# A graph layer's output, computed group by group inside the edge loop

### What is the reference?

```python
h = jnp.maximum(_layernorm(x, axis=-1), 0.0)
agg_src = jax.ops.segment_sum(h[src], dst, num_segments=6250)
agg_edge = jax.ops.segment_sum(edge_attr_128, dst, num_segments=6250)
g = jnp.concatenate([h, agg_src, agg_edge], axis=1)
out = x + jax.nn.relu(g @ W.T + b)
```

### What was edited?

The nodes are taken in 13 groups of four tiles. Once the loop is two steps past the last step that can add to a group, the group is finished there: PE makes the transposed negative of `h` with three accumulating bf16 matmuls of the parts against `minus_eye` (before: one fp32 transpose of `h`), ScalarE copies it out with scale -1, and in the last four subs of the step PE does one tile per sub, with three accumulating fp32 products (own, edges, sources). DVE adds the bias and then does the relu and the residual, in the second sub of the next step. Eleven groups are finished so; the last two (tiles 44 to 48) come after the loop. `x` is loaded again into `h` itself, a quarter in each of steps 1 to 4, and the outputs are stored during the loop. A further condition on the input chooses the other, general path where the nodes of the edges run behind an even spread by too much; `minus_eye` has a buffer of its own.

```diff
+GROUPS = [(t, min(t + FB, NT)) for t in range(0, NT, FB)]
+STEP_NODES = SPS * SUB * N // E
+LAST_STEP = [-(-(t1 * P + EARLY_NODES) // STEP_NODES) - 1 for t0, t1 in GROUPS]
+FINISHED_IN = [i + 2 for i in LAST_STEP if i + 2 < STEPS]
+LATE = len(FINISHED_IN)
+XCH = ((0, 12), (12, 24), (24, 36), (36, NT))
...
 # sync, in the loop over subs
+                    if n % SPS == 3:
+                        i = n // SPS
+                        if 1 <= i <= len(XCH):
+                            load_x(i - 1)
+                        if i - 2 in FINISHED_IN:
+                            store(FINISHED_IN.index(i - 2))
...
 # scalar
+            def copy_turned(g):
+
+                act.wait_ge(turned, g + 1)
+                w = (GROUPS[g][1] - GROUPS[g][0]) * F
+                act.activation(staged_tiles(g), turn_bank(g)[:, 0:w].rearrange("p (t f) -> p t f", f=F), ACT.Copy, scale=-1.0
+                               ).then_inc(turn_copied, 1)
...
 # vector
+            def finish(g):
...
+                dve.wait_ge(group_done, g + 1)
+                dve.tensor_tensor(s, sum_bank(g)[0:rows, 0:(t1 - t0) * F].rearrange("p (t f) -> p t f", f=F),
+                                  b_all[0:rows, :].unsqueeze(1).to_broadcast([rows, t1 - t0, F]), ALU.add).then_inc(group_read, 1)
+                dve.wait_ge(group_read, g + 1)
...
+                dve.scalar_tensor_tensor(out=hg, in0=s, scalar=0.0, in1=hg, op0=ALU.max, op1=ALU.add).then_inc(out_ready, 1)
...
-                    if i % 2 == 1:
-                        own_term(i // 2)
+                        if p == 1 and i - 1 in FINISHED_IN:
+                            finish(FINISHED_IN.index(i - 1))
...
 # tensor
-                    last = pe.transpose(turn_ps[:, k * P:(k + 1) * P], staged[:, k, :], ident[:, :])
+                    for m in range(PARTS):
+                        last = pe.matmul(turn_bank(g)[:, k * P:(k + 1) * P], parts[:, t0 + k, m, :], minus_eye[:, :],
+                                         start=m == 0, stop=m == PARTS - 1)
...
+            def finish_tile(g, k):
+
+                t0, t1 = GROUPS[g]
+                if k == 0:
+                    pe.wait_ge(turn_copied, g + 1)
+                if k < t1 - t0:
+                    t, rows = t0 + k, in_use(t0 + k)
+                    o = sum_bank(g)[0:rows, k * F:(k + 1) * F]
+                    pe.matmul(o, staged_tiles(g)[:, k, 0:rows], wt[:, 0, :], start=True, stop=False)
+                    pe.matmul(o, acc[:, 0, t * P:t * P + rows], wt[:, 2, :], start=False, stop=False)
+                    last = pe.matmul(o, acc[:, 1, t * P:t * P + rows], wt[:, 1, :], start=False, stop=True)
...
                         last.then_inc(subs_done, 1)
-                        if p == 1 and i % 2 == 0:
-                            turn_rows(i // 2)
-                        if p == 1 and i % 2 == 1:
-                            own_product(i // 2)
+                        if i in FINISHED_IN:
+                            g = FINISHED_IN.index(i)
+                            if p == 0:
+                                pe.wait_ge(apply_added, LAST_STEP[g] + 1)
+                                pe.wait_ge(subs_added, SPS * (LAST_STEP[g] + 1))
+                                turn(g)
+                            if p >= SPS - FB:
+                                finish_tile(g, p - (SPS - FB))
                 open_apply(STEPS - 1)
+                for g in range(LATE, len(GROUPS)):
+                    turn(g)
                 apply(STEPS - 1, 0, NT * PARTS)
...
-            for g, (t0, t1) in enumerate(groups):
-                if g >= 4:
-                    pe.wait_ge(last_sum, g - 3)
-                for t in range(t0, t1):
...
-                    pe.matmul(o, acc[:, 0, t * P:t * P + rows], wt[:, 2, :], start=True, stop=False)
-                    last = pe.matmul(o, acc[:, 1, t * P:t * P + rows], wt[:, 1, :], start=False, stop=True)
-                last.then_inc(last_done, 1)
+                for g in range(LATE, len(GROUPS)):
+                    for t in range(FB):
+                        finish_tile(g, t)
```

More of the change, by code:

```diff
@@ L63 @@
 GATHERS = GATHER0[STEPS]
-TURNS = 13
 assert SUBS * SUB == TAIL0
@@ L87 @@
 CHOTS = 5
-TURN = 4
-assert TURN * TURNS >= NT
+EARLY_NODES = 80
+TURNED_AT = 2
 APPLY_FROM, APPLY_TO = 2, (SPS - 1) * J
@@ L105 @@
 FB = 4
[L106 to L110, removed]
+GROUPS = [(t, min(t + FB, NT)) for t in range(0, NT, FB)]
[3 more added lines that the diff above has]
+LATE = len(FINISHED_IN)
+assert len(set(FINISHED_IN)) == LATE and LATE == len(GROUPS) - 2 and SPS * SUB * N % E == 0
+XCH = ((0, 12), (12, 24), (24, 36), (36, NT))
 def gnn_program(nc, x, src, dst, edge, W, b, out):
@@ L129, in gnn_program @@
         parts = sb("parts", [P, NT, PARTS, F], BF16)
-        staged = sb("staged", [P, TURN, F], FP32)
+        staged = sb("staged", [P, FB + 1, F], FP32)
+        minus_eye = sb("minus_eye", [P, P], BF16)
         counts_flat = sb("counts", [P, 2 * HI * CB], BF16)
@@ L144, in gnn_program @@
         gaps = sb("gaps", [ROWS, TPR], FP32)
-        offs_far = sb("offs_far", [1, 2, STEPS], FP32)
+        offs_far = sb("offs_far", [1, 3, STEPS], FP32)
         ident = sb("ident", [P, P], FP32)
@@ L176, in gnn_program @@
         tile_base = lent[0:1, 4 * ROW:4 * ROW + TPR * ROWS].bitcast(I32)
-        minus_eye = gathered[:, 0, 0, 0:P]
         offs = gathered[:, 1, :, :].rearrange("p j f -> p (j f)").bitcast(FP32)[0:1, 0:TPR * ROWS].rearrange("a (i t) -> a i t", t=SPS * J)
@@ L210, in gnn_program @@
         minus_ready = sem("minus_ready")
-        staged_ready, turned, turn_copied = sem("staged_ready"), sem("turned"), sem("turn_copied")
-        own_done, own_ready = sem("own_done"), sem("own_ready")
+        turned, turn_copied = sem("turned"), sem("turn_copied")
+        group_done, group_read, out_ready, stored = (sem(n) for n in ("group_done", "group_read", "out_ready", "stored"))
         h_stored = sem("h_stored")
@@ L236, in gnn_program @@
         g_dve = sem("g_dve")
-        x_back = [sem(f"x_back{c}") for c in range(2)]
-        last_done, last_sum, last_out, out_ready, stored = (sem(n) for n in ("last_done", "last_sum", "last_out", "out_ready", "stored"))
+        x_back = [sem(f"x_back{c}") for c in range(len(XCH))]
         def in_use(r):
@@ L260, in gnn_program, with turn_bank, sum_bank, staged_tiles @@
         g_zero = g_zero[0:1, :]
[L263 to L276, removed]
+        def turn_bank(g):
+            return turn_ps[:, :] if g < LATE else count_ps[:, g - LATE, :]
+        def sum_bank(g):
+            return turn_ps[:, :] if g < LATE else count_ps[:, g - LATE + 2, :]
+        def staged_tiles(g):
+            at = 0 if g <= LATE else FB
+            return staged[:, at:at + GROUPS[g][1] - GROUPS[g][0], :]
         def top(v):
@@ L345, in _, with load_x, store @@
             general = sp.value_load(flag[0:1, 0:1], min_val=0, max_val=1)
[L346 to L351, removed]
+            def load_x(c):
+                t0, t1 = XCH[c]
+                if t1 < NT:
+                    sp.dma_start(h[:, t0:t1, :], x_tiles(x, t0, t1)).then_inc(x_back[c], 16)
+                else:
+                    sp.dma_start(h[:, t0:NT - 1, :], x_tiles(x, t0, NT - 1)).then_inc(x_back[c], 16)
+                    sp.dma_start(h[0:NLAST, NT - 1, :], x[(NT - 1) * P:N, :]).then_inc(x_back[c], 16)
+            def store(g):
+                t0, t1 = GROUPS[g]
+                sp.wait_ge(out_ready, g + 1)
+                if t1 < NT:
+                    sp.dma_start(x_tiles(out, t0, t1), h[:, t0:t1, :]).then_inc(stored, 16)
+                else:
+                    assert t1 - t0 == 1
+                    sp.dma_start(out[t0 * P:N, :], h[0:NLAST, t0, :]).then_inc(stored, 16)
             with sp.If(general):
@@ L363, in _ @@
                             load(step, v * GSTEPS + step, g_in[k])
-                sp.wait_ge(sums_ready, 1)
-                x_loads(X1[1], x_back[0])
-                x_loads(X2[1], x_back[1])
+                for c in range(len(XCH)):
+                    load_x(c)
+                for g in range(len(GROUPS)):
+                    store(g)
             with sp.Else():
@@ L376, in _ @@
                         load_indices(n // SPS + 1)
[L377 to L380, removed]
-            for g, (t0, t1) in enumerate(groups):
[L384 to L390, removed]
+                    if n % SPS == 3:
[4 more added lines that the diff above has]
+                            store(FINISHED_IN.index(i - 2))
+                for g, f in enumerate(FINISHED_IN):
+                    if f + 2 >= STEPS:
+                        store(g)
+                for g in range(LATE, len(GROUPS)):
+                    store(g)
+            sp.wait_ge(stored, 16 * len(GROUPS))
         @block.gpsimd
@@ L480, in copy_wt @@
                 act.wait_ge(eye, 2)
-                act.activation(minus_eye, ident[:, :], ACT.Copy, scale=-1.0).then_inc(minus_ready, 1)
```

(89 more changed lines are left out.)

### What does the profiler show before the change?

One profiled execution on the slowest core, in us unless ns is written; L12 is line 12 of the kernel. 1 busy time (PEld: TensorE's weight loads), 2 busy tenths in 40 slices (PEclk: granted clock), 3 DMA queues, 4 the chain that ended last, 5 costly groups with the idle time before them and its releaser, 6 DMA issues.

```text
span 681.0 us, 22507 instructions
## 1 busy us (share of the span) xinstructions
PE 603.6 (89%) x7838; PEld 548.6 (81%) x7838; DVE 394.8 (58%) x1484; ACT 310.9 (46%) x444; POOL 460.0 (68%) x473
## 2 busy tenths in 40 slices
PE   0674999999999999999989999999999998989996
PEld 0233898898888888889889888888888987888896
DVE  8855536636656466565564665646646556366346
ACT  2992534535345444454453544535445444344300
POOL 7303777777777777777777777777777777777500
PEclk9986579999999999999999999999999999899999
DMA  9247556656656666666665665566656656556654
GB/s 246 53 139 248 145 148 176 176 155 175 178 159 170 166 176 177 157 178 161 172 176 157 177 175 161 168 162 176 179 157 174 163 171 176 140 173 176 169 135 134
DMA packets 81662, 113.26 MB, mean 166 GB/s; under 512 B 23607, under 2 KB 53407, under 8 KB 81547
## 3 DMA queue, kind: packets, MB, share of 16 engines
q1 hardware_dynamic: 59173, 65.85, 32.7%
q0 software_dynamic: 21904, 44.88, 25.5%
q10 hardware_dynamic: 470, 1.06, 0.6%
HBM read 103.75 MB, written 8.00 MB: 164 GB/s over the span
## 4 chain that ended last, share of the span: by engine, by line
POOL 56%; issue 19%; PE 13%; ACT 5%; DMA 4%; DVE 2%; DVEq 1%; POOLq 0%; SPq 0%; ACTq 0%
POOL gathered L452 56%; PE apply_ps L1014 4%; ACT h L494 2%; PE win_ps L981 2%; DMA gathered<-h_table,gather_idx 2%; PE count_ps L1071 2%; PE count_ps L1072 2%; DMA h<-x 1%; PE count_ps L999 1%; ACT parts L497 1%; PE win_ps L987 1%; PE count_ps L861 1%; DMA h_table<-parts 1%; ACT counts L550 1%; ACT parts L478 0%
## 5 line engine op out<-in xcount | busy, mean ns | idle before, releaser
L452 POOL DMA_INDIRECT gathered<-h_table,gather_idx x455 | 440.0, 967 | 168.6 <-issue 166.5
L550 ACT CAST counts<-count_ps 128x600 f32 (+1 forms) x325 | 231.1, 711 | 319.8 <-PE count_ps L999 307.0
L1014 PE MATMUL apply_ps<-counts,parts 128*128 128x140 bf16 (+1 forms) x3822 | 293.9, 216 | 16.1 <-DVE acc L761 6.4
L1014 PEld LDWEIGHTS apply_ps<-counts,parts 128*128 128x128 bf16 x3822 | 246.5, 100 | 43.0 <-issue 15.5
L981 PE MATMUL win_ps<-hot,edge_rows 128*128 128x64 f32 x1560 | 256.2, 281 | 7.7 <-DMA edge_rows<-edge_attr 7.7
L981 PEld LDWEIGHTS win_ps<-hot,edge_rows 128*128 128x128 f32 x1560 | 219.7, 198 | 11.0 <-issue 7.9
L776 DVE TENSOR_TENSOR counts<-counts,count_ps 128x50 f32 x299 | 112.3, 376 | 185.1 <-ACT counts L550 168.0
L999 PE MATMUL count_ps<-hot_code,hot_lo 128*128 128x325 bf16 x650 | 148.8, 311 | 16.9 <-DVE counts L776 14.6
L743 DVE TENSOR_SCALAR hot_code<-iota_h,code_t 128x650 bf16<-128x650 f16 x325 | 132.7, 408 | 0.1
L742 DVE TENSOR_SCALAR hot_lo<-iota_h,lo_t 128x128 bf16<-128x128 f16 x325 | 87.8, 270 | 3.0 <-PE count_ps L999 3.0
L987 PE MATMUL win_ps<-hot,gathered 128*128 128x64 bf16 x1365 | 78.5, 194 | 3.4 <-DMA gathered<-h_table,gather_idx 3.3
(11 more groups left out here) (104 smaller groups left out, 204.5 us busy)
## 6 DMA issues: line engine op xcount, KB each, us to landing
edge_rows<-edge_attr SPq DMA_DIRECT2D x156, 320.0 KB
gathered<-h_table,gather_idx POOLq DMA_INDIRECT x455
h_table<-parts SPq DMA_DIRECT2D x5, 768.0 KB
out<-h SPq DMA_DIRECT2D x12, 256.0 KB
h<-x SPq DMA_DIRECT2D x5, 512.0 KB, 9.8
edge_rows<-x SPq DMA_DIRECT2D x1, 768.0 KB, 5.4
h_table<-parts SPq DMA_DIRECT2D x1, 576.0 KB
edge_rows<-x SPq DMA_DIRECT2D x1, 512.0 KB
```

What stands on the lines that cost most here:

```text
L452: pool.indirect_dma_start(gathered[:, slot, j, :], None, h_dram, bass.IndirectOffsetOnAxis(ap=gather_idx[:, g, j:j + 1], axis=0)).then_inc ...
L550: act.copy(o.rearrange("p (a q) w -> p a q w", a=2), count_ps[:, 2 * (k % 2):2 * (k % 2) + 2, 0:HALF].rearrange("p a (q w) -> p a q w", w= ...
L1014: last = pe.matmul(apply_ps[:, 0:n], parts[:, m // PARTS, m % PARTS, :], counts[:, i % 2, m // PARTS, 0:n], start=m == 0, stop=m == NT * P ...
```

### How long did it take before?

| what | before |
|---|---|
| median of 3 runs | 684.33 us (683.28 to 685.27) |
| the profiled execution's own time | 682.84 us |
| its span | 681.0 us |
| PE busy | 603.6 us (89%) |
| POOL busy | 460.0 us (68%) |
| DVE busy | 394.8 us (58%) |
| ACT busy | 310.9 us (46%) |
| chain that ended last, by engine | POOL 56%, issue 19%, PE 13%, ACT 5%, DMA 4%, DVE 2% |
| gathers, L452 | 455 of 967 ns, 440.0 us busy, 168.6 us idle before them, 166.5 of it "issue" |
| own term on DVE, L700, from 100 to 600 us | 11 of 683 ns |
| transposes of the own term on PE, L964, from 100 to 600 us | 44, 6.9 us busy |

### What was expected?

The prediction took GpSimd and PE as nearly in balance in the loop, PE 94% busy. The loop grows by 19.6 - 12 + 3, about 11 us, against 18 saved at the end: 7 us less, 677 us, range 667 to 689.

### Faster or slower?

Slower: a run takes 0.59% more time than it did.

The changed kernel took 688.16 us (median of 7 runs, 685.64 to 691.37) against 684.33 us before (7 runs, 683.28 to 686.34): ratio 1.0059, 95% interval 1.0035 to 1.0082. It is slower by about 0.6%. The profiled execution of after took 691.37 us, the slowest of the seven, with a span of 689.6 us; that of before spans 681.0 us. So the two traces differ by 8.6 us where the medians differ by 3.8.

What follows compares the result with a forecast made beforehand.

Steps and rivals of the forecast that it cites:

- the end loses about 18 us: After the loop: only five tiles stay there instead of the products of 49, so the end gets about 18 us shorter.
- PE gets about 19.6 us of products in the loop: In the loop: the products of 44 tiles move in, 44 x 0.445 = 19.6 us of PE.
- about 12 us of it disappear in waits PE had anyway: In the loop: of the moved products, 5 us go into waits for gathers, about 7 us into waits at subs' ends.
- 5 were to be PE's waits for gathered rows: In the loop: 5 us that PE waited for gathers take up moved products, part of the 12 us.
- VectorE's passes hold up joins in eleven steps: In eleven loop steps: VectorE's second pass of 0.7 us and its wait between the two delay joins, some 3 us in all.
- moving x and out costs nothing: Transfers of x and out moved into the loop: no cost that could be seen, with the DMA engines at 0.60.
- The way named for the other side, 690 us: In the loop: PE's waits stay, it takes all 20 us, delayed joins 4 more, GpSimd held; 690 us; chance of slower 0.19.

### Why was the prediction wrong?

The forecast was 677 us, faster; measured were 688.16 us, slower than the 684.33 us before.

**The main cause.** VectorE finishes a group in two passes in a row, which take it away from joining counts for 1.33 us. In five late steps PE has to wait for that join and stands still 1.67 to 1.71 us, and four of these stalls are followed by 3.4 to 6.8 us in which PE gets 1.2 instead of 2.4 GHz. Dealing the same VectorE work out tile by tile took the time from 688.16 to 678.74 us. Putting five holds of VectorE, of 1.77 us each, into the kernel before, with nothing else of the change, took that from 684.38 to 699.74 us. Most of the loss is the clock and not the standing still: with the work dealt out, steps 15 to 25 are 12.3 us shorter in the traces, 10.7 us of it PE's busy time and 1.6 us its idle time. The granted clock over the span points the same way over all these runs: 0.954 to 0.964 in the changed kernel's seven, 0.969 to 0.976 in the five with the work dealt out; 0.949 to 0.956 in the four with the holds put in, 0.970 to 0.976 in the eight of the kernel before beside them.

**The sum of the two traces.** In steps 4 to 25 the loop is 27.2 us longer (515.4 against 488.2). PE is at half clock 23.9 us of it and busy 22.4 of those; taken as half of that, the clock costs some 11.2 us, against 1.7 in before: 9.5 us. (With VectorE's work dealt out and no half clock in these steps, PE was busy 10.8 us less than in the changed kernel, close to the 11.2.) PE's busy time is 487.3 against 457.8 us; less those 9.5 us of slower work, 20.0 us are work that was moved in. PE's idle time is 2.3 us less, though the five stalls are 8.4 us of it. The part after the loop is 18.3 us shorter and the part before step 4 is 0.3 us shorter: 9.5 + 20.0 - 2.3 - 18.3 - 0.3 = 8.6 us, the difference of the spans. The medians differ by 3.8 us: the traced execution of the changed kernel is its slowest, and that of the kernel before (682.84 us) is faster than its median.

Point by point:

- That the end loses about 18 us was right: 34.9 us fell to 16.6.
- That PE gets about 19.6 us of products in the loop was right: 20.0 us of work more, with all else that was moved. Leaving out the 88 products of edges and sources took 18.4 us of PE's work away by the same estimate.
- That about 12 us of it disappear in waits PE had anyway was wrong. In steps 4 to 14, where no long stall and no half clock disturbs the reading, PE's work grew by 7.7 us and the stretch by 7.2. Even with VectorE's work dealt out, PE's idle time in steps 4 to 25 fell only from 30.4 to 26.5 us. Of the 12 us, 5 were to be PE's waits for gathered rows; but from 100 to 600 us of the kernel before, PE itself stood still only 2.1 us for them, and these lie within the 2.9 us that its weight loads waited, so the two don't add up to 5 (the line stands below this list). PE, busy 94% of the loop already, became the limit at once: the chain that ended last was 56% GpSimd before and is 70% PE after.
- That VectorE's passes hold up joins in eleven steps, and that this costs only their 3 us, is the step that turned the sign. The hold was seen, but the sum priced it as waiting alone and put the slower clock behind it at nothing. The stalls sit in the five late steps that follow a finished group (16 to 24, every second); beside the dealt-out passes they add 1.6 us of idle time, and the half clock that follows them costs about 10 us.
- That moving x and out costs nothing held as far as tried: without the second load of x the kernel took 688.82 us. The stores were not tried apart, but the kernel with VectorE's work dealt out has all of them and is faster than before.
- The way named for the other side, 690 us, had PE's waits staying and joins delayed 4 us. That the waits stay came out, with PE's idle time only 2.3 us less; that its time was near is luck, as it too had no clock in it.

PE's waits for gathered rows, before, 100 to 600 us (us in total, times, longest):

```profile
PE win_ps L987 <- DMA gathered<-h_table,gather_idx: 2.1, 2, 1.8
```

The Trainium skill, page "TensorE: Matmul & The Clock Gate", section on the HAM clock gate, says that a monitor halves PE's clock or releases it by how busy PE has been lately. The traces here agree: in the traces of before, after and six variants, every stretch at half clock between 150 us and 640 us begins within 3.5 us of the start of a stall of PE of 0.9 us or more.

Why one long stall in five is not followed by half clock stays open, and with it the size of the loss in a single run: the changed kernel's runs differ by 5.7 us, while those with VectorE's work dealt out differ by 1.9. With the two passes parted by two subs, stalls of 0.94 to 0.97 us remained, and the time was 677.5 to 678.6 us in three runs of ten and 682.1 to 685.4 us in the others.

### What carries over to other kernels?

Work that is moved from a kernel's end into its loop is free only where the engine that does it has room there; with PE busy 94% and GpSimd issuing without a pause, 20 us moved into the loop against 18 us taken from the end gave only 5.6 us even where no long stall was left, and lost 3.8 us where five were. Place the work of a helper engine in pieces shorter than the gap to the next thing that TensorE waits for, here one tile per sub instead of four tiles in a row twice. Price a stall of TensorE with the slower clock that may follow it, not only by its own length.

### What did the hardware show that was not expected?

In a loop that keeps PE busy 94%, half clock can follow a single stall of about 2 us. Over the traces of before, after and six variants, between 150 us and 640 us, 21 of 26 stalls of 1.67 us and more were followed by 3.4 to 10.2 us at 1.2 GHz, and 3 of 20 stalls of 0.85 to 1.4 us. The five stalls of 2.13 to 2.17 us put into the kernel before are 10.7 us long together and were followed by 27.3 us at half clock; the steps that hold them became 14.5 us longer, 9.2 us of it PE's busy time and 5.3 us its idle time.

On VectorE, an operation taken out saved nothing where the wait for the operation ahead of it and a separate signal stayed: it was 1.32 us from the start of the bias pass to the join without the second pass, 1.33 us with it, and the kernel took 690.66 us without the second passes of eleven groups, against 688.16 us with them.
